# Reordering the prologue of an adapter and linear kernel: low half of h first, relu directly behind norm, b2 rows ahead of the quarters

**Profile.** The page is one execution under the profiler, slowest core; times in us unless marked ns, Lnnn a source line. Parts: engine busy times, 40 slices in busy tenths (PEclk is TensorE's granted clock), DMA queues, the critical chain, the costliest instruction groups (busy, mean ns, idle before and its releaser), DMA issues.

```text
span 612.8 us, 10739 instructions
## 1 busy us (share of the span) xinstructions
PE 601.9 (98%) x2891; PEld 495.3 (81%) x2891; DVE 525.1 (86%) x1151; ACT 522.1 (85%) x770; POOL 559.4 (91%) x263
## 2 busy tenths in 40 slices
PE   9879999999999999999999999999999999999998
PEld 7657787888888888888888888888888888888887
DVE  1769988898998899999889899889899889899673
ACT  4867889998888989888989888989889989888770
POOL 5757899999999999999999999999999999999830
PEclk9998999999999999999999999999999999999999
DMA  9999999999999999999999999999999999997222
GB/s 297 282 271 230 267 290 275 325 298 283 302 274 274 322 300 260 303 279 299 281 295 252 306 282 293 280 312 264 295 277 286 287 312 269 296 290 266 86 87 103
DMA packets 125939, 166.23 MB, mean 271 GB/s; under 512 B 11062, under 2 KB 72768, under 8 KB 121812
## 3 DMA queue, kind: packets, MB, share of 16 engines
q1 hardware_dynamic: 125524, 165.32, 96.2%
q10 hardware_dynamic: 288, 0.52, 0.3%
q0 software_dynamic: 96, 0.05, 0.0%
HBM read 132.17 MB, written 33.55 MB: 270 GB/s over the span
## 4 chain that ended last, share of the span: by engine, by line
PE 86%; DMA 4%; SPq 4%; DVE 2%; issue 2%; ACT 2%; DVEq 0%; ACTq 0%
PE o_bank L830 18%; PE o_bank L832 18%; PE o_bank L831 17%; PE n_bank L848 8%; PE d_bank L832 6%; PE d_bank L830 6%; PE d_bank L831 6%; PE y_bank L830 2%; PE y_bank L832 2%; PE y_bank L831 2%; DMA out<-out_half 2%; SPq L251 2%; DMA x_quad<-in_x 1%; DMA w_raw<-in_L_cond_W 1%; ACT x_tok L550 1%
## 5 line engine op out<-in xcount | busy, mean ns | idle before, releaser
L830 PE MATMUL o_bank<-w_hi,x1T_hi 128*128 128x512 f32 x512 | 205.7, 402 | 1.2 <-DVE x1T_lo L723 1.2
L832 PE MATMUL o_bank<-w_hi,x1T_lo 128*128 128x512 f32 x512 | 200.2, 391 | 0.0
L831 PE MATMUL o_bank<-w_lo,x1T_hi 128*128 128x512 f32 x512 | 199.2, 389 | 0.0
L441 POOL TENSOR_TENSOR w_lo<-w_raw,w_hi 128x1024 fp32r<-128x1024 f32 x62 | 147.8, 2408 | 10.2 <-ACT w_hi L524 10.2
L514 ACT ACTIVATE norm<-y,neg_mean_rstd,rstd 128x512 f32<-128x512 f32 x128 | 153.0, 1271 | 1.1 <-DVE neg_mean_rstd L708 1.1
L436 POOL TENSOR_TENSOR x_tok<-x_tok,b_bc 128x1024 f32<-128x1024 f32 x60 | 143.9, 2422 | 10.0 <-DMA b_bc<-in_L_cond_b 9.8
L407 POOL TENSOR_TENSOR xs_lo<-xT,xs_hi 128x2048 fp32r<-128x2048 f32 x28 | 129.5, 4624 | 1.4 <-ACT xs_hi L566 0.5
L658 DVE STREAM_TRANSPOSE xT<-x_quad 128x512 f32<-128x512 f32 x120 | 126.9, 1099 | 3.1 <-DMA x_quad<-in_x 3.1
L550 ACT ACTIVATE x_tok<-y,neg_mean 128x512 f32<-128x512 f32 x128 | 91.5, 717 | 33.6 <-DVE neg_mean L678 33.6
L830 PEld LDWEIGHTS o_bank<-w_hi,x1T_hi 128*128 128x128 f32 x512 | 96.3, 188 | 22.9 <-issue 2.8
L735 DVE TENSOR_TENSOR out_half<-o_bank,b_bc 128x512 f32<-128x512 f32 x127 | 86.9, 685 | 32.3 <-PE o_bank L832 30.8
(11 more groups left out here) (93 smaller groups left out, 825.1 us busy)
## 6 DMA issues: line engine op xcount, KB each, us to landing
w_raw<-in_L_cond_W SPq DMA_DIRECT2D x32, 1024.0 KB, 7.3
out<-out_half SPq DMA_DIRECT2D x63, 512.0 KB, 7.8
x_tok<-in_x SPq DMA_DIRECT2D x31, 1024.0 KB, 9.5
x_quad<-in_x SPq DMA_DIRECT2D x120, 256.0 KB, 8.3
w_raw<-in_L_cond_W SPq DMA_DIRECT2D x64, 256.0 KB, 4.0
b_bc<-in_L_cond_b SPq DMA_DIRECT2D x64, 256.0 KB, 7.5
x_tok<-in_x ACTq DMA_DIRECT2D x2, 256.0 KB, 3.4
x_tok<-in_x SPq DMA_DIRECT2D x2, 256.0 KB, 4.1
```

The source lines that it names most:

```text
L441: pool.tensor_tensor(w_lo[q][:, c:c + 2, :], w_raw[q][:, c:c + 2, :], w_hi[q][:, c:c + 2, :].bitcast(F32), ALU.subtract).then_inc(w_lo_don ...
L830: pe.matmul(acc, lhs_hi, rhs_hi, start=first, stop=False)
L831: pe.matmul(acc, lhs_hi, rhs_lo, start=False, stop=False)
L832: return pe.matmul(acc, lhs_lo, rhs_hi, start=False, stop=last)
```

**Old kernel.**

- time, median of 3: 611.79 us (609.99 to 613.36)
- profiled execution, its own time: 614.65 us, span of the trace 612.8 us
- PE busy: 601.9 us (98%)
- POOL busy: 559.4 us (91%)
- DVE, ACT busy: 525.1 us (86%), 522.1 us (85%)
- DMA: 166.23 MB, mean 271 GB/s
- PE waits, 40 to 50 us: busy 5.96 of 10 us, granted clock 0.83

**Reference program.**

```python
h = relu(x @ W1[lang] + b1[lang])             # 512 -> 128
y = x + h @ W2[lang] + b2[lang]
x1 = x + layernorm(y) * gamma[lang] + beta[lang]
out = x1 + x1 @ W[cat] + b[cat]               # W[cat]: 512 x 512
```

**Modification.** Four orders change, all in the prologue. SyncE: in steps 1 and 2 the next sample's b2 row is loaded ahead of the x quarters. VectorE: `low_h` of sample 1 goes ahead of both turns of x, the variance chain of sample 1 ahead of the last two `low_x1`; in step 2 only one turn is left ahead of `low_h`. ScalarE: `deviation` of sample 1 goes ahead of two `high_x1`; in step 2, W2 of sample 2 is rounded and relu run directly behind the norm, and W2 of sample 3 is rounded last. GpSimd: `low_w2` of sample 2 moves from the end of step 1 to behind the b2 addition of step 2, and that of sample 3 to the end of step 2.

```diff
@@ SyncE, step
+                if loads and not k.since(2):
+                    sp.wait_ge(x_b2_done, NT)
+                    load_b2(lang, q)
                 if loads:
                     if k.since(2):
                         sp.wait_ge(x1_lo_done, k.count(NC, 1, 0))
                     load_params(lang, (k.x + 1) % 3)
+                if k.last(2):
+                    sp.wait_ge(x_b2_done, k.count(NT, 0, NT))
+                    load_b2(lang, q)
                 if quads:
                     sp.wait_ge(xT_done, k.count(NC, 0, NC))
                     load_x_quads(k.sample(-2), p)
                 if linear:
                     store(k, 2, 0)
-                if loads:
+                if loads and k.since(3):
                     sp.wait_ge(x_b2_done, k.count(NT, 0, NT))
                     load_b2(lang, q)
@@ GpSimd, step
-                    if follow:
+                    if k.last(2):
+                        low_w2(p, k.count(1, 0, 1))
+                    elif follow:
                         low_w2(q, k.count(1, -1, 1))
...
-                if follow and not k.since(2):
+                if k.last(2):
                     low_w2(q, k.count(1, -1, 1))
@@ ScalarE, step
-                if follow:
+                if k.last(2):
+                    high_w2_of_next(Step(0, 1))
+                    relu(k)
+                elif follow:
                     high_w2_of_next(k)
                 high_w(k, 0)
                 high_w(k, 2)
-                if adapter:
+                if adapter and not k.last(2):
                     relu(k)
...
                 high_x1(k, 3)
+                if k.last(2):
+                    high_w2_of_next(k)
@@ ScalarE, prologue
             square(k1, 3)
+            deviation(k1)
             high_x1(k1, 2)
             high_x1(k1, 3)
-            deviation(k1)
-            high_w2_of_next(k1)
@@ VectorE, step
                     output(k, 1)
                     turn_next_x(k, 0)
-                    turn_next_x(k, 1)
                     low_h(k)
                     x1(k, 0)
...
                 if k.last(2):
+                    turn_next_x(k, 1)
                     turn_next_x(k, 2)
                     turn_next_x(k, 3)
@@ VectorE, prologue
+            low_h(k1)
             turn_next_x(k1, 0)
-            low_h(k1)
             turn_next_x(k1, 1)
...
+            variance(k1)
+            inverse_deviation(k1)
             low_x1(k1, 2)
             low_x1(k1, 3)
-            variance(k1)
-            inverse_deviation(k1)
             turn_next_x(k1, 2)
             turn_next_x(k1, 3)
```

**Outcome.** Run time stayed within half a per cent, down by 0.4%.

The kernel after takes 609.62 us (608.51 to 610.34 over 13 runs) against 611.79 us before (609.99 to 613.36 over 13 runs): ratio 0.996, 95% interval 0.9947 to 0.9973. That is 2.2 us less.

The account below looks back on a forecast made before the run. TensorE was taken as the bound behind the prologue, GpSimd close behind. Savings of 4.0, about 1.3 and about 0.5 us (partly lost) made 5.5 us; less 1 us, the forecast was 607.3 us, range 604.8 to 610.8.

Parts of the forecast that it names:

- the pause's size: TensorE's wait of 4.04 us for the low half of h, before sample 2's down product; closing it was to save 4.0 us.
- the forecast 5.5 us: Total gain forecast at TensorE from the closed pause, faster matmuls and sample 1's earlier low half, before 1 us was deducted.
- The term for sample 1: Prologue: the earlier low half of sample 1 brings about 0.5 us, partly lost as deviation moves ahead.
- The clock term: Matmuls behind the pause before sample 2's down product take 0.63 us instead of 0.39; avoiding this saves about 1.3 us more.
- The chain of reasons: Step 2: relu waits behind sample 3's W2 rounding; freeing it advances low half and TensorE, and the gain arrives nearly whole.
- the 41.8 us of the sum: VectorE, sample 2: quarters near 40.7 us, then turn (1.05 us) and low half (0.69 us), ending near 42.5 us.
- What was deducted: 1 us off the gain at TensorE: GpSimd waits for DMA again (3.21 us at 56.57 us), and loads cannot fully move forward.
- The way to the other side: Saturated queue: later b2 rows and quarters land as before, GpSimd sets the pace, the gain is given back: 612.5 us.

**Why the prediction was right in direction and gave too large a gain.**

The forecast was 607.3 us with a range of 604.8 to 610.8, 4.5 us faster. Measured were 609.62 us, 2.2 us faster (ratio 0.996, 0.9947 to 0.9973): inside the range, on the forecast side, half the size. The forecast was a gain of 0.7%; measured is 0.4%, which counts as the same time, the case given 0.23. Faster had been given 0.72.

**The main cause of the measured 2.2 us** is that the low half of h of sample 2 is formed earlier on VectorE, because its relu no longer stands behind the rounding of sample 3's W2 and of W and because the norm ahead of it ends earlier. In two profiles that are each about 1 us below their median (before 610.92 us, after 608.60 us) that half starts at 43.41 and 40.06 us, 3.35 us earlier; TensorE's third step at 54.06 and 50.88 us, 3.2 us earlier; the spans are 609.1 and 606.8 us, 2.3 us apart. With the relu alone put back behind those roundings the kernel took 612.30 us, the whole gain gone. The early relu is needed, but not enough: moved alone in the kernel before it brought no gain that can be measured (611.75 us). The orders of sample 1 (low half ahead of the turns, variance ahead of the last low parts) are part of it: with them put back the kernel took 610.85 us and that half came at 41.50 us. The earlier b2 rows are not (609.31 us without them, 609.62 us with them), nor is the turn moved behind the low half (608.85 us without that move).

**The step that failed: the pause's size.** The prediction took "4.0 us saved" from the one profiled execution, where TensorE waits 4.04 us for the low half. The same program profiled a second time waits 1.13 us, since sample 3's W2, needed at 39.0 us, was there at 39.68 us instead of 42.19 us. The profile had the warning: the profiled execution took 614.65 us, the median was 611.79 us. A wait for a load in an execution 2.9 us above the median need not be the wait of the median. Between those two profiles 2.5 us are this load and 1.2 us one wait for a store. Against the second one the down product starts only 2.0 us earlier after the change (42.13 and 44.16 us), not the forecast 5.5 us.

**The term for sample 1 was too small.** The earlier low half of sample 1 was put at about 0.5 us, partly lost. With the orders of sample 1 put back the kernel took 610.85 us, 1.2 us above the kernel after by the medians, and the low half of sample 2 came 1.44 us later.

**The clock term had the wrong place.** The prediction added 1.3 us because six matmuls behind the pause were slow. The granted clock there was 0.83 over 40 to 50 us, the lower level of 1.2 GHz for part of it, after 4 us in which TensorE did nothing: starts 0.43 us apart (48.12, 48.54, 48.97) against 0.23 us at 2.4 GHz. The Trainium skill, TensorE: Matmul & The Clock Gate, Part 1, puts the start-to-start time of a cold matmul of 512 columns at 426.7 ns; the trace agrees. But those slow matmuls cost nothing. The next step of TensorE began 9.90 us after the down product in that profile (56.57 - 46.67) and 9.90 us in the one with fast matmuls (54.06 - 44.16), because it waits for VectorE's chain of low half, x1, output, y, variance and low x1. Slow matmuls filled time in which TensorE would have waited, 0.40 us of wait there against 1.81 us. The first profile of the kernel before:

```profile
48.12 0.63 PE L830 MATMUL y_bank<-w_hi,hT_hi 128*128 128x512 f32 x1
48.54 0.63 PE L831 MATMUL y_bank<-w_lo,hT_hi 128*128 128x512 f32 x1
...
56.57 0.47 PE L830 MATMUL o_bank<-w_hi,x1T_hi 128*128 128x512 f32 x1 [0.40 <-DVE x1T_lo L723]
```

Where TensorE sets the pace, slow matmuls do cost. With only the load of sample 3's W2 moved ahead, the low half came 1.7 us earlier than in the kernel before profiled again, but behind a wait of 1.80 us the matmuls of the linear layer ran 0.43 us from start to start; that cost 1.6 us, and both spans are 609.1 us. The timed executions point the same way. Of 59 executions of the kernel before, timed beside the experiments, 36 had a mean granted clock of 0.991 to 0.997 and a median of 612.52 us, 23 had 0.999 or 1.000 and a median of 611.05 us. All 13 of the kernel after, in a round of their own, had 1.000. So between executions at the full clock some 1.4 us of the gain remain (611.05 and 609.62 us); that the rest comes from falls of the clock that no longer happen is an estimate, as no run parts such a fall from the wait ahead of it.

**What was right.** The chain of reasons: a relu behind a load that it does not need, then low half, then TensorE, and a gain that lasts. In nine profiles of eight kernels the end comes 510.8 to 510.9 us after the relu of sample 5, so nothing behind that point gives a gain back, and the loads followed. The early b2 row landed sooner than the forecast 35 to 37 us (GpSimd's addition starts at 33.56 us), and the low half was earlier than the 41.8 us of the sum, as the quarters came at 39.02, not 40.7 us.

**What was deducted, for another reason.** 1 us was taken off because GpSimd waits for b2; after, its waits for b2 in the steps are 0.9 us in all, down from 9.8 and 3.2 us in the two profiles of the kernel before. What did come back is 0.8 us from sample 3 to 4 (19.04 us instead of 18.22 us): the three turns at the end of step 2 (3.10 us instead of two) put VectorE behind. Its x1 of step 3 starts 1.6 us after TensorE begins to turn the norm (60.14 and 58.51 us), in the kernel before 0.7 us after (62.41 and 61.70 us). TensorE then waits 0.30 us at 70.58 us, and its down product is slower by 0.2 us. All four profiled kernels with three turns there show 18.98 to 19.05 us for this step. Of those with two, the kernel before (twice) and the one with only the W2 load moved show 18.19 to 18.22 us; the kernel after with two turns in front shows 19.04 us, but there VectorE waits twice for a store (0.28 and 0.56 us), and the one with the relu alone 22.20 us, with a late store and slow matmuls in it. With two turns in front the median was no worse, 608.85 us. So the third turn as the cause of the 0.8 us is read from profiles, and no run shows it in the time.

**The way to the other side** (quarters and b2 late, gain given back) was half seen: with the relu moved alone the kernel took 611.75 us (609.23 to 614.08), no measurable gain. In its profile the quarters came at 40.38 us, two turns kept the low half at 42.44 us, and a store that landed late cost VectorE 2.13 and TensorE 2.24 us near 70 us. The clock fell behind it, and store and slow matmuls together cost 4.0 us. So a gain was given back, but by a store and the clock and not by GpSimd.

**What stays open.** Why the relu alone gains so much less than with the orders of sample 1: its profile shows late quarters, a store and a fall of the clock, but it is one execution, the slowest of ten, and its interval (0.996 to 1.001) still reaches the gain of the whole change. Seven of the ten had a mean granted clock of 0.994 or 0.997; the three at 1.000 took 609.23, 609.60 and 613.11 us. No run changed the stores. The runs also say nothing on why the same loads land 2.5 us apart between executions.

TensorE's busy share stood at 98% before and 99% after while VectorE's chain decided the prologue. The Trainium skill, Perfetto Trace Analysis, Identifying the Most-Contended Engine, warns that matmul busy time is a poor measure of closeness to the roofline. In this case a share that moved by one point did not show what mattered, the order of waits in the first 80 us.

**What to carry to other kernels.**

Before a pause caused by a load is priced, compare the profiled execution's own time with the median; if it is long by as much as the pause, take a second profile (here 4.04 us became 1.13 us). In a pipeline whose steady distance is fixed, follow the one operation in the prologue that the others follow by a constant (here the low half of sample 2, 10.6 to 10.95 us ahead of TensorE's third step) and judge every reordering first by when that operation starts. Then look further: the profile with only a load moved had it 1.7 us earlier and no shorter span. Compare the mean granted clock of the executions as well, since a pause that is closed can also spare slow matmuls later. An operation moved behind it is not free if its engine leads the next step: the profiles with a third turn there lose 0.8 us in that step.

**What the runs showed that was not expected.**

- The pause of TensorE behind one late load was 4.04 us in one execution of a program and 1.13 us in another, and the kernel before spread over 3.4 us in 13 runs, the kernel after over 1.8 us in 13.
- Six matmuls at the lower clock cost nothing where VectorE's chain ended later: 9.90 us to the next step with and without them. In a linear layer, where TensorE set the pace, a stretch at the lower clock cost 1.6 us.
- The kernel before had a mean granted clock of 0.997 or less in 36 of 59 executions (median 612.52 us, 611.05 us in the others), the kernel after in none of 13.
- One load moved ahead of the quarters, no compute engine's order touched, brought 0.9 us (610.90 us, ratio 0.9976, 0.9955 to 0.9998).
